# Signals of TensorE given once per pair of quads and twice per transform, in a relational graph kernel

## What was changed

In `sum_windows` TensorE increments a semaphore once after each pair of quads, where it did so after each quad; those who waited for a count of quads (GpSimd before it gathers into the ring again, VectorE before it builds window masks, ScalarE before it keeps a pair, VectorE at the end) now wait for a count of pairs. In the transform of the two passes that make a next table (`by_part=True`) the semaphore of five steps is incremented by 2 after bank 1 and by 3 after bank 4, where it was incremented by 1 after each bank. The waits for it are as before.

```diff
--- before.py
+++ after.py
@@ -333,7 +333,7 @@
         features_stored, features_loaded = sems("features_stored", 2), sems("features_loaded", 2)
         landed = sems("landed", RINGS)
         in_order = sem("in_order")
-        quad_done, pair_kept = sem("quad_done"), sem("pair_kept")
+        pair_done, pair_kept = sem("pair_done"), sem("pair_kept")
         window_masked, tile_masked = sem("window_masked"), sem("tile_masked")
         row_step = sem("row_step")
         ROWS_SPREAD, REL_TURNED, REL_KEPT, ROWS_PLACED, ROWS_KNOWN = 3, 4, 6, 7, 8
@@ -664,10 +664,10 @@
 
             def gather_pass(l, table, width):
                 if l:
-                    pool.wait_ge(quad_done, l * GROUPS)
+                    pool.wait_ge(pair_done, l * NP)
                 for n in range(GROUPS):
                     if n >= RINGS and l < L:
-                        pool.wait_ge(quad_done, l * GROUPS + n - RINGS + 1)
+                        pool.wait_ge(pair_done, l * NP + (n - RINGS) // PAIR + 1)
                     elif n >= RINGS:
                         pool.wait_ge(released, n - RINGS + 1)
                     for c in chunks_of(n):
@@ -954,8 +954,8 @@
                 for k in range(first, end):
                     chunks = range(CHUNKS_AT_ONCE * k, min(CHUNKS_AT_ONCE * (k + 1), CH))
                     if l or k > 1:
-                        reused = l * GROUPS + (2 * PAIR * (k - 1) if k > 1 else 0)
-                        dve.wait_ge(quad_done, reused)
+                        reused = l * NP + (2 * (k - 1) if k > 1 else 0)
+                        dve.wait_ge(pair_done, reused)
                     shape = [P, len(chunks), WINDOW]
                     nc.vector.tensor_tensor(window_masks(k)[:, 0:len(chunks), :],
                                             rel_T[:, chunks[0]:chunks[-1] + 1].unsqueeze(2).to_broadcast(shape),
@@ -1268,7 +1268,7 @@
                 normalise(root[:, i, :], L * USES[b] + j, b)
                 upcoming_masks(L - 1, i + 2)
                 if last:
-                    dve.wait_ge(quad_done, L * GROUPS)
+                    dve.wait_ge(pair_done, L * NP)
                     nc.vector.tensor_scalar(code[:, :], code[:, :], R.bit_length() - 1, None, ALU.arith_shift_right
                                             ).then_inc(code_shifted, 1)
 
@@ -1493,7 +1493,7 @@
 
             def keep_pairs(l, pairs):
                 for p in pairs:
-                    act.wait_ge(quad_done, l * GROUPS + min(PAIR * (p + 1), GROUPS))
+                    act.wait_ge(pair_done, l * NP + p + 1)
                     if l or p >= SUM_RING:
                         act.wait_ge(added, tile_added(l, tiles_of_pair(p - SUM_RING) - 1) if p >= SUM_RING
                                     else tile_added(l, -1))
@@ -1644,7 +1644,7 @@
                     last = nc.tensor.transpose(turn_ps[:, k, :], z[:, b, k * P:(k + 1) * P], ident[:, :])
                 last.then_inc(turned[b], 1)
 
-            def transform(step, use, b, banks, first=False, lead=False, between=None):
+            def transform(step, use, b, banks, first=False, lead=False, between=None, by_part=False):
                 found = None
                 if banks[0] == 0:
                     pe.wait_ge(xT_ready[b], use + 1)
@@ -1659,11 +1659,15 @@
                         last = nc.tensor.matmul(bank[q][:, 0:width], xT[:, b, k, :],
                                                 weights[:, k, 512 * q:512 * q + width],
                                                 start=(k == 0), stop=(k == K - 1))
-                    last.then_inc(transformed[b], 2 if first and q == NB - 2 else 1)
+                    if not by_part:
+                        last.then_inc(transformed[b], 2 if first and q == NB - 2 else 1)
+                    elif q in PARTS_END:
+                        last.then_inc(transformed[b], PARTS_END[q])
                     if q == 0 and between:
                         found = between()
                 return found
 
+            PARTS_END = {1: 2, NB - 1: NB - 2}
             AHEAD = list(range(NB - 2))
             REST = list(range(NB - 2, NB))
             FIRST_REST = REST[:-1]
@@ -1753,7 +1757,7 @@
                             last = nc.tensor.matmul(pair_ps[p % 2][at_row:at_row + WINDOW, q % PAIR * D:(q % PAIR + 1) * D],
                                                     window_masks(k)[:, c % CHUNKS_AT_ONCE, :], slot(c % RING, D),
                                                     start=True, stop=True)
-                        last.then_inc(quad_done, 1)
+                    last.then_inc(pair_done, 1)
 
             def sum_tile(l, i, j, b):
                 pe.wait_ge(tile_masked, l * NT + i + 1)
@@ -1782,7 +1786,7 @@
                         turn_sum(l, j, b)
                     sum_windows(l, late)
                     if i:
-                        transform((l + 1) * NT + i - 1, (l + 1) * USES[b] + j, b, AHEAD + REST)
+                        transform((l + 1) * NT + i - 1, (l + 1) * USES[b] + j, b, AHEAD + REST, by_part=True)
                     if i < NT:
                         sum_tile(l, i, i // 2, i % 2)
 
```

## The computation

```
h = relu(layernorm(x))
for l in range(3):
    xr  = einsum('nd,rde->rne', h, W_rel[l])          # 8 types
    agg = segment_sum(xr[edge_type, src], dst)
    h   = relu(agg + h @ W_root[l] + bias[l])
x = x + h
h = relu(layernorm(x)) @ Wv + bv
q, k = h @ wq + bq, h @ wk + bk
c = leaky_relu(q[src] + k[dst], 0.2)
attn = exp(c - segment_max(c, dst)[dst]); attn /= segment_sum(attn, dst)[dst]
out = x + segment_sum(h[src] * attn, dst)
```

## Baseline

| | |
|---|---|
| time, median of 3 runs | 4535.69 us (4531.8 to 4541.15) |
| the profiled execution | 4533.64 us, span 4531.9 us |
| GpSimd (POOL) | 3129.5 us busy, 69% |
| TensorE matmuls (PE) | 3200.3 us busy, 71% |
| VectorE (DVE) | 1886.8 us busy, 42% |
| ScalarE (ACT) | 1222.6 us busy, 27% |
| chain that ended last | POOL 48%, PE 24%, issue 18%, DMA 4%, ACT 3%, DVE 2% |

### Its profile

One profiled execution on the slowest core, in us unless ns is written; L12 is line 12 of the kernel. 1 busy time (PEld: TensorE's weight loads), 2 busy tenths in 40 slices (PEclk: granted clock), 3 DMA queues, 4 the chain that ended last, 5 costly groups with the idle time before them and its releaser, 6 DMA issues.

```text
span 4531.9 us, 48781 instructions
## 1 busy us (share of the span) xinstructions
PE 3200.3 (71%) x14171; PEld 1939.2 (43%) x14171; DVE 1886.8 (42%) x4736; ACT 1222.6 (27%) x2949; POOL 3129.5 (69%) x3305
## 2 busy tenths in 40 slices
PE   9997778787775777777776454544454677777777
PEld 4444444443442343433333232322232566666666
DVE  4445555554553333333333222222222555555554
ACT  2231111111111111111111000000001676767776
POOL 2135777777774777777775777777775777777775
PEclk9997888888887888888888666666666888888888
DMA  6545666666664444445443344443443444444443
GB/s 216 187 181 193 201 220 211 209 213 200 211 210 146 149 156 152 158 150 159 150 150 130 113 115 117 115 117 114 115 117 96 117 120 119 118 119 120 120 118 88
DMA packets 239996, 680.98 MB, mean 150 GB/s; under 512 B 60188, under 2 KB 111988, under 8 KB 215028
## 3 DMA queue, kind: packets, MB, share of 16 engines
q0 software_dynamic: 152400, 419.03, 32.4%
q1 hardware_dynamic: 73256, 245.85, 14.8%
q10 hardware_dynamic: 14076, 12.93, 1.0%
HBM read 501.99 MB, written 175.58 MB: 150 GB/s over the span
## 4 chain that ended last, share of the span: by engine, by line
POOL 48%; PE 24%; issue 18%; DMA 4%; ACT 3%; DVE 2%; ACTq 0%; DVEq 0%; POOLq 0%; SPq 0%
POOL ring L674 48%; PE bank L1659 10%; PE both_sums L1767 4%; DMA ring<-table,code 4%; PE pair_ps L1864 3%; PE pair_ps L1753 2%; ACT masks L1565 2%; PE bank L1796 1%; PE bank L1814 1%; PE bank L1820 1%; ACT wide L1542 1%; DVE chunk_max L1382 0%; DVE wide L1306 0%; PE turn_root L1644 0%; PE turn_root L1659 0%
## 5 line engine op out<-in xcount | busy, mean ns | idle before, releaser
L674 POOL DMA_INDIRECT ring<-table,code x2361 | 2304.8, 976 | 841.8 <-issue 745.7
L1753 PE MATMUL pair_ps<-ring,masks 128*32 128x256 f32 x4722 | 450.8, 474 | 1038.1 <-DMA ring<-table,code 1019.0
L1659 PE MATMUL bank<-wide,xT 128*128 128x512 f32 x2352 | 1169.6, 654 | 3.6 <-ACT xT L1445 3.6
L674 POOL DMA_INDIRECT ring<-h_table,code x787 | 748.5, 951 | 271.8 <-issue 258.1
L1659 PEld LDWEIGHTS bank<-wide,xT 128*128 128x128 f32 x2352 | 485.1, 213 | 638.1 <-issue 632.3
L1501 ACT COPY masks<-pair_ps 128x512 f32<-128x512 f32 x297 | 173.5, 584 | 1866.8 <-PE pair_ps L1753 1866.8
L1753 PEld LDWEIGHTS pair_ps<-ring,masks 128*32 128x32 f32 x4722 | 122.3, 120 | 1257.6 <-issue 1199.0
L1767 PE MATMUL both_sums<-masks 128*128 128x256 f32 x2058 | 536.8, 419 | 1.6 <-ACT masks L1501 1.6
L1864 PE MATMUL pair_ps<-ring,stage 128*128 x1764 | 505.2, 435 | 35.6 <-ACT stage L1581 35.6
L1767 PEld LDWEIGHTS both_sums<-masks 128*128 128x128 f32 x2058 | 446.2, 217 | 82.6 <-issue 3.3
L1864 PEld LDWEIGHTS pair_ps<-ring,stage 128*128 128x128 f32 x1764 | 369.2, 221 | 96.4 <-issue 45.1
(11 more groups left out here) (247 smaller groups left out, 2636.5 us busy)
## 6 DMA issues: line engine op xcount, KB each, us to landing
table<-stage SPq DMA_DIRECT2D x144, 1024.0 KB
back<-table SPq DMA_DIRECT2D x49, 1024.0 KB, 7.2
ring<-table,code POOLq DMA_INDIRECT x2361
ring<-h_table,code POOLq DMA_INDIRECT x787
h_table<-stage SPq DMA_DIRECT2D x49, 130.0 KB, 2.6
back<-h_table ACTq DMA_DIRECT2D x49, 130.0 KB, 2.2
features<-xT SPq DMA_DIRECT2D x49, 128.0 KB, 4.0
first_T<-features SPq DMA_DIRECT2D x49, 128.0 KB, 3.7
```

The source lines that it names most:

```text
L674: pool.indirect_dma_start(slot(c % RING, width), None, table, bass.IndirectOffsetOnAxis(ap=code[:, c:c + 1], axis=0)).then_inc(landed[n % ...
L1659: last = nc.tensor.matmul(bank[q][:, 0:width], xT[:, b, k, :], weights[:, k, 512 * q:512 * q + width], start=(k == 0), stop=(k == K - 1))
L1753: last = nc.tensor.matmul(pair_ps[p % 2][at_row:at_row + WINDOW, q % PAIR * D:(q % PAIR + 1) * D], window_masks(k)[:, c % CHUNKS_AT_ONCE, ...
```

## Forecast, written ahead of the run

GpSimd's gathers were taken to set the pace within the three relational passes, the last tiles' chain between passes. The terms 2.6 + 0.2 + 2.6 + 2.0 = +7.4 us gave 4543 us, range 4535 to 4550.

## On the chip

Change in run time: +0.16%.

| | before | after |
|---|---|---|
| time, median of 23 runs each | 4538.54 us (4531.8 to 4546.99) | 4545.08 us (4537.9 to 4554.01) |
| ratio, 95% interval | 1 | 1.0016 [1.0010, 1.0022] |
| the profiled execution | span 4531.9 us | span 4546.9 us |

The change made the kernel slower by 0.16%, about 7.3 us (the two medians are 6.5 us apart). The interval lies clear of 1, so the change is slower; its upper end, 0.22%, lies just above 0.2%. The two spans are single executions 15.0 us apart, twice the measured effect, so the place of the effect has to be read by stretches of the trace and not from the spans.

What follows compares the result with a forecast made beforehand.

Steps and rivals of the forecast that it cites:

- the signal per pair of quads would do nothing: In the relational passes, ring quads come free at most one quad later, gathers have ten quads of room: no cost.
- TensorE gains nothing by fewer signals: In TensorE's matmuls, which already run on across banks with no pause where a signal is given: no gain.
- The rival by which the kernel would get faster: Shorter TensorE instruction stream or smoother table stores in the first two passes: about 4524 us; faster by over 0.2%, chance 0.05.
- the last tile's drain would be 2.6 us later at each end: Last tile of the first and second passes: copy of bank 3 and its store +2.6 us at each end.
- z (the sum that the next tile's transform waits for) would be 1.0 us later: VectorE busy after transforms near pass ends: +0.2 us for two tiles in the first, +1.0 us for each of two in the second.
- the delay hides in all other tiles: Elsewhere a tile has about 20 us for a transform of 8 us, so the delay hides.

## Looking back

### Why the prediction was right

The forecast was 4543 us, 7.4 us more than the 4535.69 us of three runs; over 23 runs the kernel went from 4538.54 us to 4545.08 us, a ratio of 1.0016 [1.0010, 1.0022], about 7.3 us. The time lies 2.1 us above the forecast since the starting point is 2.9 us higher over 23 runs than over three; between the medians the change cost 6.5 us. The main cause is shown: at the ends of the first two relational passes nothing but the last tiles' chain runs towards the store that lets GpSimd gather again, and signalling the transform only after banks 1 and 4 puts the copy of bank 3 out of PSUM in the very last tile, and with it the last store, 2.52 us later at each end (9.69 us after the transform's start in place of 7.17). With the last four tiles of each pass signalled after each bank again, and all others left as changed, the kernel was back at 1.0002 [0.9993, 1.0011]; with the transform's two signals alone it took 1.0022 [1.0013, 1.0031].

- **That the signal per pair of quads would do nothing** was right: alone it gave 1.0003 [0.9994, 1.0012]. GpSimd's waits put down to TensorE never exceeded 0.3 us, the usual gap between its gathers, before and after.
- **That TensorE gains nothing by fewer signals** was right: in the last tile the 16 matmuls of four banks take 7.13 us with a signal after each bank and 7.13 us with the two signals of the change. The rival by which the kernel would get faster, by a shorter instruction stream or table stores at better times, for 4524 us, found nothing: no kernel of these runs was faster than the one before.
- **That the last tile's drain would be 2.6 us later at each end**: 2.52 and 2.53 us. When VectorE copied bank 3 ahead of two loop terms, the delay fell to 0.86 us, the wait for bank 4 alone; so about 1.65 us come from the copy of bank 2 and the two terms that now stand between the signal and the copy. With the very last tile signalled after each bank the copy was back at 7.17 us and the ratio was 1.0007 [0.9998, 1.0016].
- **That z (the sum that the next tile's transform waits for) would be 1.0 us later for each of two tiles at the second end and 0.1 us at the first**: 0.76 us at the second (the last two transforms start 13.21 us apart in place of 12.45) and 0 at the first (13.31 both). VectorE was free 3.8 to 3.9 us after the transform's end and not 4.0. This term was sized at 2.2 us and measured 1.5.
- **That the delay hides in all other tiles** was right: with two signals in 45 of 49 tiles of both passes the ratio was 1.0002 [0.9993, 1.0011], so no cost was measured, though by the time alone up to 5 us isn't excluded.
- The sum of the terms as measured is 2.52 + 2.53 + 2 x 0.76 = 6.6 us, inside the interval of 4.5 to 10 us (0.10% to 0.22% of 4538.54). What the traces have beyond it, 0.6 us and 0.5 us for the transform of the third tile from the end at the two ends (8.83 us after 8.23, 9.35 after 8.84), is TensorE's clock; single executions of kernels with the same signals differ there by up to 2.3 us at the first end. At the second end that transform took 8.84 and 8.88 us in the two kernels with a signal after each bank in all tiles, and 9.35 to 9.37 us in three with the two signals, so about 0.5 us there may belong to the change; no run tests it.

What the reasoning left out is that a longer wait also costs clock. With two signals TensorE idled 1.3 us for z of the last tile, and its transform still ran at a granted clock of 1.00. With one signal per transform it idled 3.1 and 3.7 us at the second end, and the transforms behind these pauses ran at 0.83 and took 8.57 us in place of 7.13; at the first end it idled 2.4 and 2.9 us, and they ran at 0.81 and took 8.83 us. That is 1.4 to 1.7 us for each of the last two tiles that the same reasoning had at nothing. For the change itself the reasoning did without this term by luck: nothing in it said that its own pauses would stay short enough. The size came out close in part by two misses that offset each other: the terms were 0.8 us too large in sum, while the slower clock in the third tile from the end, 1.1 us over both ends in the traces, stood in no term.

### What to carry to other kernels

Before fewer signals are given, find the places where the consumer of a signal is the only thing running: there a signal held back by one bank is paid in full, though it costs nothing that could be measured in the tiles where another engine sets the pace. Price the late signal by all the serial steps of the consumer that pile up behind it (here a copy and two terms beside the wait for the half bank), and keep the fine signals for the last tiles if the coarse ones are wanted elsewhere. Whole spans of single executions, here 15.0 us apart for an effect of 7.3, don't place such an effect; intervals between the same two instructions, which repeat to 0.03 us, do.

### What the runs showed of the hardware

- A semaphore increment after each bank cost TensorE no time that the trace shows: the 16 matmuls of four banks took 7.13 us with four signals and with one signal in them, at a granted clock of 1.00.
- TensorE's clock was lower behind each longer pause in the chain of the kernel with one signal per transform (pauses of 3.1 and 3.7 us, the transform behind them at a granted clock of 0.83 in 8.57 us; pauses of 2.4 and 2.9 us, at 0.81 in 8.83 us), and at 1.00 behind pauses of 0.5 to 1.3 us in the kernels before and after (7.13 us). The 0.83 is the mean of that stretch, a part of it at 1.2 GHz and the rest at 2.4 GHz. That agrees with the Trainium skill, "TensorE: Matmul & The Clock Gate", section "Part 1: The HAM clock gate", by which the clock passes either half or all of its pulses, depending on how busy the engine has been.
- Two 256 KB stores that become ready together end later than one by itself: with banks 2 and 3 copied at the same time, the second store was issued about 0.3 us later, behind the first, and took 2.80 and 2.82 us in place of 2.34 and 2.32 us. The copy's start to the first gather took 4.95 and 4.65 us in place of 4.21 and 3.88 us.
